# Attention scores of four heads: from three stacked reduced-precision products to one fp32 matmul per row group

## What was changed

Scores are made for four heads at once, as four fp32 matmuls, each on its own group of 32 rows and into its own bank; one semaphore step tells that all four are there. They wait for the last exponent of the round before, since the banks are the same four. The split of q and k into halves, the copies into `stack`, and `stack` and `qk_parts` themselves are gone; the rotated q and k are kept twice, one for each parity of m. All that is turned on TensorE (probabilities, normalized inputs, v, inverse sums, the modulation's rows) takes turns in two banks, in one order that a generator lists. The projections of q, k and v for the next group are cut into pieces and put between the turns of the probabilities. The normalized inputs are kept twice, one for each parity of the batch. The loop over the batches is written out.

```diff
-        s_bank, pt_bank, pr, tr, vo = bank[0:3], bank[3:5], bank[5], bank[6], bank[7]
+        s_bank, turn_bank, pr, vo = bank[0:HG], bank[HG:HG + 2], bank[6], bank[7]
...
-        ht_hi, ht_lo = t["pair_x"]
+        ht = (t["pair_x"], [sb(f"ht_odd_{part}", [P, KB, T], F32R) for part in ("hi", "lo")])
-        qk_swap = sb("qk_swap", [P, T])
-        qk_rot = sb("qk_rot", [P, 2, T])
-        qk_parts = sb("qk_parts", [P, 4, T], F32R)
-        stack = sb("stack", [P, 2, 2, HG, T], F32R)
+        qk_swap = sb("qk_swap", [P, 2, T])
+        qk_rot = sb("qk_rot", [P, 2, 2, T])
...
+        PROJECT = (("A q 0 4", "B q 4 5", "C q 5 6"),
+                   ("A q 6 10", "B q 10 12", "D k 0 6"),
+                   ("A k 6 10", "B k 10 12", "D v 0 2"),
+                   ("A v 2 6", "B v 6 8", "C v 8 10", "D v 10 12"))
...
-            def scores(uu, slot, u, copied):
-                pe.wait_ge(s["exp_done"], uu + 1 + S_FREE - s_back[u])
-                h, q = u % HG, u // HG
-                if q == 0:
-                    pe.wait_ge(stacked[slot][h], copied)
-                nc.tensor.matmul(s_bank[s_of[u]][:], stack[0:3 * HS, slot, 0, h, q * P:(q + 1) * P],
-                                 stack[0:3 * HS, slot, 1, h, :], start=True, stop=True).then_inc(s["sc_done"], 1)
+            def scores(m, q):
+                if m or q:
+                    pe.wait_ge(s["exp_done"], m * U + q * HG)
+                if q == 0:
+                    pe.wait_ge(s["rotated"], 2 * m + 2)
+                for h in range(HG):
+                    hs = slice(h * HS, (h + 1) * HS)
+                    ins = nc.tensor.matmul(s_bank[h][:], qk_rot[hs, m % 2, 0, q * P:(q + 1) * P], qk_rot[hs, m % 2, 1, :],
+                                           start=True, stop=True)
+                ins.then_inc(s["sc_done"], 1)
...
+            for m in range(M):                                   # TensorE
+                b, g = divmod(m, G)
+                for q in range(NT):
+                    u0 = m * U + q * HG
...
+                    scores(m, q)
+                    if u0:
+                        probs_transposes(u0 - 1)
+                    if g == LT_GROUP and b < B - 1:
+                        norm_transposes(b + 1, q)
+                    if g == MOD_GROUP and q == MOD_ROUND:
+                        mod_rows(b)
+                    fill("A")
+                    probs_transposes(u0)
+                    fill("B")
+                    probs_transposes(u0 + 1)
+                    fill("C")
+                    if q == 0 and m:
+                        sums(m - 1, 1, (0, 1))
+                    if q == 2:
+                        sums(m, 0, (0, 1))
+                    probs_transposes(u0 + 2)
+                    if q == 0 and m:
+                        sums(m - 1, 1, (2, 3))
+                        inv_transposes(m - 1)
+                    fill("D")
+                    if q == 1:
+                        v_transposes(m)
...
+                    exponent(u0)                                 # ScalarE, each round
+                    exponent(u0 + 1)
+                    evac_probs(u0)
+                    exponent(u0 + 2)
+                    if m + 1 < M and q in (1, 2):
+                        evac_qk(m + 1, q - 1)
+                    evac_probs(u0 + 1)
+                    exponent(u0 + 3)
+                    evac_probs(u0 + 2)
...
+                    dve.wait_ge(s["sc_done"], m * NT + q + 1)    # VectorE, each round
+                    for h in range(HG):
+                        u = q * HG + h
+                        nc.vector.tensor_reduce(neg_max[:, m % 2, u:u + 1], s_bank[h][:], AX.X, ALU.max,
+                                                negate=True).then_inc(s["neg_max_done"], 1)
+                    if q == 0 and m:
+                        inverse(m - 1)
+                    if q == 1 and m:
+                        normalize_output(m - 1)
+                    if m + 1 < M:
+                        if q == 1:
+                            rope_swap(m + 1, 0)
+                        if q == 2:
+                            rope_sin(m + 1, 0)
+                            rope_swap(m + 1, 1)
+                            rope_sin(m + 1, 1)
...
+                    if ahead and g == LT_GROUP and q < 2:
+                        split_norm(b + 1, q)
+                    if ahead and g == LT_GROUP and q == 3:
+                        split_norm(b + 1, 2)
+                        split_norm(b + 1, 3)
...
-            def rope_hi(m, which, slot, copied):
-                dve.wait_ge(s["rotated"], 2 * m + which + 1)
-                if copied is not None:
-                    for h in range(HG):
-                        dve.wait_ge(stacked[slot][h], copied)
-                nc.vector.tensor_copy(qk_parts[:, 2 * which, :], qk_rot[:, which, :]).then_inc(s["qk_hi_done"], 1)
-            def rope_lo(m, which):
-                dve.wait_ge(s["qk_hi_done"], 2 * m + which + 1)
-                nc.vector.tensor_tensor(qk_parts[:, 2 * which + 1, :], qk_rot[:, which, :],
-                                        qk_parts[:, 2 * which, :].bitcast(F32), ALU.subtract).then_inc(s["qk_split"], 1)
```

More of the change, by code:

```diff
@@ L220, in stage_attention @@
[L220 to L230, removed]
-        FLY_LEVELS, FLY_PIECES = 4, 4
[L234 to L254, removed]
+        M = B * G
@@ L269, in v_turned, with turn_uses @@
[L269 to L283, removed]
+        def turn_uses():
+            yield from (("norm", 0, kb) for kb in range(KB))
+            for m in range(M):
[3 more added lines that the diff above has]
+                    if u0:
+                        yield "probs", u0 - 1
+                    if g == LT_GROUP and b < B - 1:
+                        yield "norm", b + 1, q
+                    if g == MOD_GROUP and q == MOD_ROUND:
+                        yield "mod", b
+                    yield from (("probs", u0 + i) for i in range(HG - 1))
+                    if q == 0 and m:
+                        yield "inv", m - 1
+                    if q == 1:
+                        yield "v", m
+            yield "probs", M * U - 1
+            yield "inv", M - 1
@@ L312, in _ @@
[L312 to L350, removed]
@@ L352, in _, with load_mod, load_x @@
-            with sp.Fori(0, last_b) as b:
-                batch(b, False)
-            batch(last_b, True)
+            def load_mod(b):
+                sp.dma_start(mod_w[:], mod_rows_by_block[b]).then_inc(s["mod_loaded"], 16)
+            def load_x(b):
+                sp.wait_ge(s["turned"], turned("norm", b - 1, KB - 1))
+                if b < B:
+                    sp.dma_start(xt[:], x_by_batch[b]).then_inc(s["x_loaded"], 16)
+                else:
+                    sp.wait_ge(s["attn_stored0"], 16 * G // 2)
+                    sp.wait_ge(s["attn_stored1"], 16 * G // 2)
+                    sp.dma_start(xt[:], t["attn_d"][0].rearrange("g p t -> p g t")).then_inc(s["ot_loaded"], 16)
@@ new lines, in _ @@
+            load_x(1)
+            for m in range(M):
+                b, g = divmod(m, G)
+                if g == 0:
+                    if b:
+                        sp.wait_ge(s["wd_stored"], b * 16)
+                    sp.wait_ge(s["modc_done"], 2)
+                    sp.dma_start(wdn[:, 0, :], wd_rows[b]).then_inc(s["wd_loaded"], 16)
+                    if b == 0:
+                        load_mod(0)
+                if g == 1 and b < B - 1:
+                    sp.wait_ge(s["mod_added"], b + 2)
+                    load_mod(b + 1)
+                if m == G:
+                    sp.dma_start(wo_raw[:], a["L0_attn_Wo"].rearrange("(k p) n -> p k n", p=P)).then_inc(s["wo_loaded"], 16)
+                    sp.dma_start(out_scale[GB, :], a["L0_ffn_Wscale_dp"].partition_broadcast(B)).then_inc(
+                        s["out_scale_loaded"], 16)
+                if m == M - 2:
+                    sp.wait_ge(s["gates_ready"], 1)
+                    sp.dma_start(t["out_gate_d"], gate[GB, :]).then_inc(s["gates_stored"], 16)
+                if g == G - 1:
+                    if b < B - 1:
+                        load_x(b + 2)
+                    sp.wait_ge(s["butterfly"], (b + 1) * FLIES)
+                    sp.dma_start(t["wd_d"][b], wdn[:, 0, :]).then_inc(s["wd_stored"], 16)
+                sp.wait_ge(s["vo_free"], m + 1)
+                sp.dma_start(t["attn_d"][b, g], attn_out[:, m % 2, :]).then_inc(s[f"attn_stored{m % 2}"], 16)
@@ L400, in sums, with mod_rows @@
-            def sums(m, slot, pair, js):
-                if js[0] == 0:
-                    if pair == 0:
-                        pe.wait_ge(s["vo_free"], m + 1)
+                ins.then_inc(s["turned"], 1)
+            def mod_rows(b):
+                pe.wait_ge(s["mod_loaded"], (b + 1) * 16)
+                out = turn_into("mod", b)
+                for n in range(4):
+                    ins = nc.tensor.matmul(out[n * HS:(n + 1) * HS, :], silu_c[:, b, :], mod_w[:, n, :],
```

(81 more changed lines are left out.)

592 lines of the change are left out of this document (233 added, 359 removed).

## What the kernel has to compute

```python
mod = (_silu(L0_c) @ L0_wmod).reshape(4, 6, 1, -1)
sa, ca, ga, sb, cb, gb = (mod[:, i] for i in range(6))
...
h = _layernorm(x) * (1 + ca) + sa
x = x + ga * attention(h)
h = _layernorm(x) * (1 + cb) + sb
x = x + gb * ffn(h)                      # Hadamard transforms, 512 -> 2 x 2048 -> 512

def attention(x):                        # 16 heads of 32 channels
    q, k, v = (x @ W + b for each of q, k, v, split into heads)
    q, k = apply_rope(q), apply_rope(k)  # pairs of channels, turned by the token's angle
    attn = softmax(einsum('bhqd,bhkd->bhqk', q, k) / sqrt(32))
    attn = attn * tril                   # the mask comes behind the softmax: all 512 keys are in its sum
    return einsum('bhqk,bhkd->bhqd', attn, v) @ Wo + bo
```

## Where the time went without the edit

| | before |
|---|---|
| median of three runs | 1156.51 us |
| the profiled execution's own time | 1155.81 us |
| its span | 1154.1 us |
| mean granted clock of TensorE | 0.971 |
| busy: PE | 1049.2 us (91%) |
| busy: DVE (VectorE) | 657.8 us (57%) |
| busy: ACT (ScalarE) | 476.6 us (41%) |
| busy: POOL (GpSimd) | 314.6 us (27%) |
| DMA copies into `stack` | 192 of 128 KB |

### One profiled run, no edit

How to read it: one execution, slowest core, us unless ns; L and a number is a source line. 1 busy time by engine, 2 the same in 40 slices (tenths; PEclk the granted TensorE clock), 3 DMA queues, 4 the chain that set the end, 5 groups by cost and what they waited for, 6 DMA issues and landing times.

```text
span 1154.1 us, 17221 instructions
## 1 busy us (share of the span) xinstructions
PE 1049.2 (91%) x5381; PEld 774.0 (67%) x5381; DVE 657.8 (57%) x1077; ACT 476.6 (41%) x1085; POOL 314.6 (27%) x421
## 2 busy tenths in 40 slices
PE   3788898899889987799599999999999999999996
PEld 1465556556555654576268888888888888788775
DVE  4478977887888767265534443434434434444466
ACT  2287778777787878356421111111111111111000
POOL 1347655665667565263420000000000000000000
PEclk8889999999999998899899999999999999999999
DMA  6242335344333344543041010000100100000033
GB/s 242 55 129 65 102 113 163 72 117 145 93 100 100 104 129 115 192 146 130 36 146 37 19 37 19 0 36 18 36 18 0 55 0 36 18 1 1 0 119 118
DMA packets 44992, 88.42 MB, mean 77 GB/s; under 512 B 4924, under 2 KB 9344, under 8 KB 43400
## 3 DMA queue, kind: packets, MB, share of 16 engines
q1 hardware_dynamic: 42120, 81.45, 23.4%
q10 hardware_dynamic: 2688, 6.29, 1.5%
q0 software_dynamic: 128, 0.03, 0.0%
HBM read 45.80 MB, written 16.79 MB: 54 GB/s over the span
## 4 chain that ended last, share of the span: by engine, by line
PE 47%; DVE 2%; issue 1%; DVEq 0%
PE bank L1481 30%; PE bank L1495 14%; PE bank L958 1%; PE bank L951 1%; DVE acc L1581 1%; PE bank L956 1%; DVE acc L1585 0%; DVE act_f L1562 0%; DVE pair_x_hi L1567 0%; DVE acc L1589 0%; DVE pair_x_lo L1569 0%; DVEq L1580 0%; DVEq L1588 0%; DVEq L1560 0%; DVEq L1562 0%
## 5 line engine op out<-in xcount | busy, mean ns | idle before, releaser
L608 ACT ACTIVATE probs<-bank,neg_max 128x512 f32<-128x512 f32 x256 | 178.7, 698 | 78.2 <-DVE neg_max L792 65.7
L1562 DVE SCALAR_TENSOR_TENSOR act_f<-bank,ffn_scale,act_f 128x512 f32<-128x512 f32 x64 | 48.1, 751 | 251.7 <-PE bank L1481 251.7
L1538 ACT ACTIVATE act_f<-bank,ffn_scale 128x512 f32<-128x512 f32 x64 | 44.1, 689 | 335.5 <-PE bank L1481 335.4
L792 DVE TENSOR_REDUCE neg_max<-bank 128x1 f32<-128x512 f32 x256 | 170.8, 681 | 17.2 <-PE bank L397 16.2
L397 PE MATMUL bank<-stack 96*128 96x512 f32 x256 | 121.0, 474 | 29.5 <-ACT probs L608 21.9
L890 POOL TENSOR_SCALAR_AFFINE_SELECT probs_t<-probs_t 128x128 f32<-128x128 f32 x256 | 89.9, 353 | 167.1 <-ACT probs_t L586 166.1
L1581 DVE TENSOR_TENSOR acc<-bank,acc 128x512 f32<-128x512 f32 x128 | 88.2, 689 | 54.7 <-PE bank L1495 54.5
L422 PE MATMUL bank<-ident,probs 128*128 128x128 f32 x640 | 115.6, 279 | 1.6 <-ACT probs_t L586 1.5
L586 ACT ACTIVATE probs_t<-bank 128x128 f32<-128x128 f32 (+3 forms) x256 | 113.6, 444 | 5.1 <-PE bank L422 4.9
L1495 PE MATMUL bank<-wdn_hi,pair_x_hi 128*128 128x512 f32 x256 | 104.0, 406 | 3.9 <-DVE pair_x_lo L1569 2.1
L1481 PE MATMUL bank<-h_hi,wug_hi 128*128 128x512 f32 x256 | 103.5, 404 | 1.8 <-DVEq L1554 1.8
(11 more groups left out here) (178 smaller groups left out, 1898.7 us busy)
## 6 DMA issues: line engine op xcount, KB each, us to landing
stack<-qk_parts SPq DMA_DIRECT2D x192, 128.0 KB, 2.4
wdn<-in_L_ffn_W_down SPq DMA_DIRECT2D x4, 1024.0 KB, 4.9
attn_d<-attn_out SPq DMA_DIRECT2D x16, 256.0 KB, 2.0
tile_b<-in_L_wmod SPq DMA_DIRECT2D x4, 1024.0 KB, 6.0
wd_d<-wdn SPq DMA_DIRECT2D x4, 1024.0 KB, 4.0
xs<-in_L_attn_x SPq DMA_DIRECT2D x4, 1024.0 KB, 6.6
x_d<-xs SPq DMA_DIRECT2D x16, 256.0 KB, 4.1
raw_dn<-wd_d SPq DMA_DIRECT2D x8, 512.0 KB, 3.4
```

The lines of the kernel that those rows point to most:

```text
L608: nc.scalar.activation(probs[:, u % NPB, :], s_bank[s_of[u]][:], ACT.Exp, bias=neg_max[:, g % 2, u:u + 1], accum_out=row_sum[:, g % 2, u:u ...
L792: nc.vector.tensor_reduce(neg_max[:, g % 2, u:u + 1], s_bank[s_of[u]][:], AX.X, ALU.max, negate=True).then_inc(s["neg_max_done"], 1)
L1538: nc.scalar.activation(act_f[:, ib % 2, :], g_bank[ib % 2][:], ACT.Silu, scale=fs[:, 1, bass.ds(e * EB + ib, 1)]).then_inc(s["silu_done"], 1)
L1562: nc.vector.scalar_tensor_tensor(out=f, in0=u_bank[ib % 2][:], scalar=fs[:, 0, bass.ds(e * EB + ib, 1)], in1=f, op0=ALU.mult, op1=ALU.mult ...
```

## Forecast, written ahead of the run

No engine was taken as full in the attention stage; each round was a chain of scores, first reduction, exponents and evictions. 1156.5 - 12 (start) - 19 (rounds) + 10 (VectorE's late work) = about 1135 us, range 1100 to 1165 us.

## Measured

New time over old: 1.011, so slower.

The kernel after took 1168.55 us (median of four runs, 1166.38 to 1170.33) against 1155.80 us before (the three runs above and a fourth): a ratio of 1.011, with a 95% interval of 1.0089 to 1.0131. It became slower, and the prediction of 1135 us (1100 to 1165) failed.

What follows compares the result with a forecast made beforehand.

Steps and rivals of the forecast that it cites:

- The start: Start of the attention stage: without casts, subtractions and stack copies the first exponent comes at about 47 us, 12 us gained.
- Who waits for whom: Attention stage: exponents waited 65.7 us for reductions, which stand in VectorE's order behind rope work.
- The round, the step that failed: Attention rounds as a chain of 5.7 and 6.4 us, mean about 6.0 us; 64 rounds take 386 us, 19 us less.
- The other terms of the round: Within a round: scores 1.0 us, first reduction 0.7 us, four exponents of 0.7 us, two evictions of 0.44 us between.
- the 10 us set aside: Attention rounds: VectorE's split, normalization and rope work that runs over a round gives back about 10 us.
- Overlap of the row groups: Scores of a round: if row groups overlap, four fp32 scores take about 1.0 us at full clock, an estimate.
- The rival I named: Attention rounds: partial overlap or rope delaying the first reduction makes a round 7 us, about 1185 us; slower overall 0.21.

## Looking back

### Why the prediction was wrong

The change made the kernel slower by 12.7 us (1155.80 to 1168.55 us) mainly because TensorE, in its fixed order, has other work ahead of the scores on which each round of four units (four heads, 128 queries) waits. Four rounds make a group of heads. In the first two of every four the scores start 1.63 and 1.26 us after the exponent that frees their banks, where the other two show that 0.2 us is all that the hop from ScalarE to TensorE takes. With three blocks of sums and six products of k left out, which stand just there, the kernel took 1135.30 us; with all steps reordered and nothing left out, 1111.19 us, a ratio to the kernel before of 0.963.

- **The start.** Doing without the copies into the stack and the splitting of q and k was forecast to bring the first exponent 12 us forward; it came 14.7 us earlier (58.74 to 44.02 us). Right.
- **Who waits for whom.** Exponents were said to wait for reductions that stand behind rope work on VectorE, and to stop doing so. They waited 65.7 us before and 4.8 us after. Right; but the waits for TensorE grew (ScalarE's evictions of turned probabilities: 4.9 to 60.4 us).
- **The round, the step that failed.** It was forecast as a chain of scores, first reduction, four exponents and two evictions, with hops of 0.3 us in all, 6.0 us in the mean; measured are 6.73 us for each of 64 rounds. The chain had TensorE start the scores as soon as the fourth exponent was done, and put TensorE's other work at nothing. In truth 0.82 us go by in the mean, some 0.65 us more than the hop, or 41 us in 64 rounds. In the first round of a group the second half of the earlier group's sums and the turn of the inverse sums stand there, in the second six products of k, which wait for ScalarE to evict q, and the turn of v. Against the 0.3 us that the forecast had for all hops it is 0.52 us a round, 33 us: about the whole miss (1135 to 1168.55 us). I read the chain from ScalarE's and VectorE's rows and did not lay TensorE's list of a round beside it, though the diff has it.
- **The other terms of the round.** Scores to first reduction 1.26 us in the mean, forecast as 1.0: 17 us in 64 rounds. First reduction to first exponent 1.05 us, forecast as 0.7 with 10 us in all for VectorE's late work: 22 us more than the 0.7. Exponents with the evictions between them 3.64 us, forecast as 4.0, 25 us less: two instructions on ScalarE follow each other closer than their durations say (an eviction of 0.38 us at 186.37 us, the next exponent at 186.63). With the 10 us set aside these nearly cancel, and the delay is what is left. The late first exponents are not VectorE's doing, for they waited only 4.8 us for reductions: where they come late, ScalarE has evictions ahead of them that wait for turns made behind the scores (in one round scores at 202.32 us, the turn at 203.39, its eviction at 204.09, another at 204.63, and the exponent at 205.31, 1.78 us after the first reduction).
- **Overlap of the row groups.** Forecast as four scores in about 1.0 us; 1.14 us measured, and 3.70 us when all four were put on one row group, with which the kernel took 1373.96 us. Right in kind, a little short in size.
- **The rival I named** (overlap only in part, or rope ahead of the first reduction, so that a round takes 7 us and the kernel 1185 us; its own terms, 1156.5 - 12 + 43, give 1187.5) had the size nearer and the cause wrong. The row groups overlap. The first reduction came 1.26 us after the scores in the mean and 1.21 us in the median, so what holds it up, rope or other work, is some 3 us in all.
- **Moving one piece does not mend it.** With the second half of the sums and the inverse turn moved behind the next scores, the kernel took 1167.30 us: that delay fell to 0.30 us, and the next round's first exponent came 2.01 us after its reduction instead of 0.86, since ScalarE had the eviction of that turn ahead of it. The reordered kernel moves steps on all engines together: exponents close together, turns and evictions behind the next scores, where ScalarE waits anyway. Of what it gained in the attention stage (55 us) about half is delay (0.82 to 0.40 us a round) and nearly as much comes from exponents that stand closer together (3.64 to 3.26 us).
- **What is not the reason.** The granted clock was 1.00 through three quarters of the stage, and 0.98 in its mean in both kernels. fp32 scores do cost: with float32r scores of the rounded values alone, in the unchanged order, the kernel took 1131.78 us, 37 us less. So either price alone, that of fp32 or that of the order, is larger than the loss, and without either the kernel would have beaten the old one. But the forecast had the first in its sum, nearly at its size, and the second not at all; and the reordered kernel beats the old one with the same fp32 scores.
- **Open.** What follows the last exponent took 693.7 us, 690.4 us before. Its code did not change, and in the other runs with this code it took 689.0 to 693.6 us, so the 3.3 us are no larger than what runs differ by; no run looked for the reason.

### What to carry to other kernels

Where a change ties several units to one wait, write down what each in-order engine still has in its list at the moment the wait ends, the engine that makes the awaited result first of all; a chain through the other engines' durations does not show it. If the work ahead of the wait is more than the hop, the change and the order belong together: the same instructions took 1168.55 us in one order and 1111.19 us in another. Moving one step alone left the time at 1167.30 us, because the in-order engine that takes its result then waited in its place.

### What the runs showed of the hardware

Four fp32 matmuls of 32 rows and 512 columns on four row groups took 1.14 us, on one row group 3.70 us: 3.2 times as long. The Trainium skill, page "TensorE: Matmul & The Clock Gate", section "Why this matters for your kernels", gives 3.07 as the speedup of four tiles of 32 rows and 512 columns, without naming the type; the trace, with fp32, comes near it. The same four in float32r took 0.51 us.

I had not expected that less work makes the kernel slower. With two thirds of each projection left out TensorE was busy for about 74 of 100 us in the stage instead of 87 to 90, its granted clock fell from 1.00 to 0.91 to 0.98 in the mean, that is to 1.2 GHz for part of the time, and the kernel took 1175.15 us (one run) instead of 1168.55 us. A run that leaves work out measures that work's price only if the granted clock stays the same.
